# Expert results scattered to token order instead of gathered from expert order

**Profiler page.** One profiled execution on the slowest core, in us unless ns is written; L12 is line 12 of the kernel. 1 busy time (PEld: TensorE's weight loads), 2 busy tenths in 40 slices (PEclk: granted clock), 3 DMA queues, 4 the chain that ended last, 5 costly groups with the idle time before them and its releaser, 6 DMA issues.

```text
span 2732.7 us, 64218 instructions
## 1 busy us (share of the span) xinstructions
PE 2058.7 (75%) x17604; PEld 1336.3 (49%) x17788; DVE 1719.0 (63%) x5052; ACT 1409.8 (52%) x3258; POOL 1128.9 (41%) x1397
## 2 busy tenths in 40 slices
PE   1899999898999947999179988888888882788000
PEld 0355455444555547999135544544455541677000
DVE  3777777777777524343478877877777754444444
ACT  0366666565666615777126655556555661566000
POOL 1112444343433354333533345445454325322776
PEclk9899999999999958999579999999999995899555
DMA  5232234222332032222334333433334303233222
GB/s 147 62 100 66 68 97 104 71 68 80 91 100 69 26 101 61 69 69 66 92 87 116 87 88 107 115 84 91 83 102 111 80 25 109 84 96 94 85 85 80
DMA packets 232254, 233.42 MB, mean 85 GB/s; under 512 B 31324, under 2 KB 211996, under 8 KB 223740
## 3 DMA queue, kind: packets, MB, share of 16 engines
q1 hardware_dynamic: 172608, 176.42, 24.3%
q0 software_dynamic: 17088, 35.03, 4.7%
q10 hardware_dynamic: 42300, 18.78, 2.4%
HBM read 127.76 MB, written 103.42 MB: 85 GB/s over the span
## 4 chain that ended last, share of the span: by engine, by line
PE 43%; DVE 19%; issue 13%; POOL 9%; ACT 6%; DMA 4%; ACTq 3%; SPq 1%; DVEq 1%; another core or an unknown queue 0%; POOLq 0%
PE o_ps L196 7%; DVE neg_max L493 6%; PE m_ps L218 5%; PE s_ps L1363 5%; PE m_ps L1373 5%; PE s_ps L180 5%; POOL last_got_sb L1213 4%; PE m_ps L213 4%; PE s_ps L178 3%; DMA k_stack<-stack_dram 3%; PE misc L238 2%; ACT probs L377 2%; ACTq L1410 1%; PE misc L297 1%; ACT x_hidden L1395 1%
## 5 line engine op out<-in xcount | busy, mean ns | idle before, releaser
L493 DVE TENSOR_REDUCE neg_max<-m_ps 128x1 f32<-128x384 f32 (+3 forms) x1408 | 861.9, 638 | 336.3 <-PE m_ps L218 283.3
L377 ACT ACTIVATE probs<-s_ps 128x1024 f32<-128x1024 f32 (+3 forms) x1024 | 693.5, 702 | 435.5 <-PE s_ps L180 411.6
L218 PE MATMUL m_ps<-k_stack,q_stack 128*128 128x128 bf16 (+3 forms) x1984 | 496.7, 307 | 0.0
L213 PE MATMUL m_ps<-causal_sb,ident_sb 128*128 128x128 bf16 (+2 forms) x1408 | 356.9, 253 | 173.1 <-DVE neg_max L493 106.8
L180 PE MATMUL s_ps<-q_stack,k_stack 128*128 128x384 bf16 (+3 forms) x1928 | 477.4, 299 | 0.0
L178 PE MATMUL s_ps<-ident_sb,causal_sb 128*128 128x128 bf16 x2048 | 412.9, 222 | 36.0 <-ACT probs L377 18.5
L196 PE MATMUL o_ps<-probs,v_aug 128*32 128x512 f32 (+3 forms) x4096 | 382.9, 446 | 0.6
L1200 POOL DMA_INDIRECT sorted_in<-route_rows,route_row x256 | 255.6, 998 | 174.3 <-DVE route_row L1043 107.0
L1395 ACT ACTIVATE x_hidden<-s_ps,x_tile_tail 128x128 f32<-128x128 f32 x828 | 243.7, 367 | 103.0 <-PE s_ps L1363 63.3
L213 PEld LDWEIGHTS m_ps<-causal_sb,ident_sb 128*128 128x128 bf16 x1408 | 138.8, 99 | 318.2 <-DVE neg_max L493 239.0
L1459 POOL COPY x_tile_w<-x_w 128x512 f32 (+1 forms) x278 | 151.1, 544 | 307.6 <-PE s_ps L1363 307.6
(11 more groups left out here) (205 smaller groups left out, 2829.0 us busy)
## 6 DMA issues: line engine op xcount, KB each, us to landing
q_stack<-stack_dram SPq DMA_DIRECT2D x64, 512.0 KB, 7.4
k_stack<-stack_dram SPq DMA_DIRECT2D x64, 512.0 KB, 9.1
stack_dram<-part SPq DMA_DIRECT2D x64, 384.0 KB
x_rows<-sorted_in SPq DMA_DIRECT2D x278, 64.0 KB, 1.8
sorted_out<-x_out ACTq DMA_DIRECT2D x278, 64.0 KB, 1.6
stack_dram<-part SPq DMA_DIRECT2D x64, 256.0 KB
stack_dram<-part SPq DMA_DIRECT2D x64, 128.0 KB
kept_dram<-route_shared SPq DMA_DIRECT2D x16, 256.0 KB, 2.3
```

The lines of the kernel that those rows point to most:

```text
L213: mm(bank[:, :, keys - P:keys], W.ident16[:, :], W.causal[:, :].unsqueeze(1).to_broadcast([P, heads, P]), start=True, stop=False, skip_gro ...
L218: last = mm(bank[:, h - h0, :], A.q_stack[:, nxt, pair, qt * P:(qt + 1) * P], A.k_stack[:, nxt, half, pair, 0:keys], start=False, stop=(h ...
L377: do(A.probs[:, g % 4, :, 0:T - kt * P], W.s_ps[:, 2 * (g % 2):2 * (g % 2) + 2, 0:T - kt * P], ACT.Exp, scale=SCALE).then_inc(A.probs_read ...
L493: v.tensor_reduce(A.neg_max[:, ph, qt, h0:h0 + heads], W.m_ps[:, g % 2, 0:heads * (qt + 1) * P].rearrange("p (h k) -> p h k", h=heads), AX ...
```

**Starting point.**

- median of 3 runs: 2729.49 us
- profiled execution: 2734.48 us, span 2732.7 us
- busy, share of the span: PE 75%, VectorE 63%, ScalarE 52%, GpSimd 41%
- 1110 to 1160 us (experts of layer 0): PE 50.00, VectorE 20.14, ScalarE 38.53, GpSimd 18.96 us of 50
- 2400 to 2450 us (experts of layer 1): PE 40.64, VectorE 24.47, ScalarE 31.93, GpSimd 14.55 us of 50
- 2550 to 2600 us (last collection): PE 0.00, VectorE 24.02, ScalarE 0.00, GpSimd 39.66 us of 50
- gathers, line 1213: 128 of 1033 ns in layer 1's attention, 128 of 1003 ns in the last collection
- the deviation on GpSimd, lines 1263 and 1265: 0.25 us from 2611.32, 1.05 us from 2611.65
- a 512 KB load of q_stack, k_stack, issue to landing: 7.4 us, 9.1 us
- DMA of the busiest slice of the span: 147 GB/s

**Computes.**

```python
# layer 0: 8 experts, width 512          # layer 1: 14 experts, width 256
probs = softmax(flat @ router_w)          # x @ gate_w.T
topw, topi = top_k(probs, 2)              # layer 1 divides the weights by their sum
h = silu(flat @ w1[e] + b1[e])            # gelu in layer 1
y = h @ w2[e] + b2[e]
out = sum over the two chosen e of topw * y[e]
x = x + layernorm(residual + out)         # layer 1 clips to -100..100 before the norm
```

**Patch.**

- A row in `sorted_in` gets two more columns: twice the token's number, in batch order, and the number of its first expert. VectorE writes them next to the row. Padding and spare rows carry numbers behind the real ones.
- In the expert stage VectorE works out, for every slot, the row of `token_out` for each of the 128 results: twice the token's number, plus one if this expert isn't the token's first. GpSimd scatters the 128 rows there. ScalarE's store is gone.
- A collection loads a batch's results with one plain DMA of 512 KB. The gathers, and VectorE's computation of their indices, are gone.
- The copy of the first matrix goes from GpSimd to VectorE. The second matrix and the biases are no longer copied: TensorE, ScalarE and VectorE read them in place at an address from a register, which each of the three reads in every slot.
- The row buffer of the expert stage has eight places instead of four, and the padding rows are prepared on GpSimd before the expert stage.

```diff
 def place (VectorE, per batch)
+        v.tensor_copy(R.rows[:, turn, :, C], W.token[:, bass.ds(b * TT, TT)])
+        v.tensor_copy(R.rows[:, turn, :, C + 1], R.best_f[:, :, 0])
...
-def gather(pool, nc, R, W, b, turn, k, buf=0, bufs=1):
...
-    pool.indirect_dma_start(R.got[buf][:, t, j, :], None, W.sorted_out[0:R.slots * P, :],
-                            bass.IndirectOffsetOnAxis(ap=R.got_row[:, turn, t, j:j + 1], axis=0)
-                            ).then_inc(R.gathered[buf], 16)
...
 def collect_load
     sp.dma_start(R.kept[buf][:, :, :], W.kept[b].rearrange("(t p) c -> p t c", p=P)).then_inc(R.kept_loaded[buf], 16)
+    sp.dma_start(R.got[buf][:, :, :, :], W.token_out[bass.ds(b * (TOP * T), TOP * T), :]
+                 .rearrange("(t p j) c -> p t j c", p=P, j=TOP)).then_inc(R.got_loaded[buf], 16)
...
 def experts_tensor
-            pe.wait_ge(X.tail_ready[i], X.before // 2 + i4 * 2 + (k - 1) // 2 + 1)
+            e = expert_of(pe, R, s - 1)
...
-                          X.tile_tail[:, (k - 1) % 4, f * C:(f + 1) * C],
+                          X.tail[:, bass.ds(e, 1), f * C:(f + 1) * C].rearrange("p a f -> p (a f)"),
...
 def experts_scalar
+            e = expert_of(act, R, s + 1)
...
-                                            bias=X.tile_tail[:, (k + 1) % 4, R.chunks * C + f:R.chunks * C + f + 1])
+                                            bias=X.tail[:, bass.ds(e, 1), R.chunks * C + f])
...
-            nc.scalar.activation(X.tile_tail[:, (k + 2) % 4, :], X.tail[:, bass.ds(e, 1), :]
-                                 .rearrange("p a f -> p (a f)"), ACT.Copy).then_inc(X.tail_ready[k % 2], 1)
...
-            act.dma_start(W.sorted_out[bass.ds((s - 2) * P, P), :], X.out[:, (k - 2) % 4, :]
-                          ).then_inc(X.out_written[(k - 2) % 4], 16)
...
 def experts_vector
-            if k % 2 == 0:
-                e = expert_of(dve, R, s + 2)
...
-                v.tensor_copy(X.tile_tail[:, (k + 2) % 4, :], X.tail[:, bass.ds(e, 1), :]
-                              .rearrange("p a f -> p (a f)")).then_inc(X.tail_ready[k % 2], 1)
+            e = expert(s + 2, k + 2)
+            v.tensor_copy(X.tile_w1[:, i, :], X.w1[:, bass.ds(e, 1), :].rearrange("p a f -> p (a f)")).then_inc(X.w1_ready, 1)
...
+            v.scalar_tensor_tensor(X.ids[:, b:b + 1], X.rows[:, (k - 1) % 8, C + 1:C + 2], W.numbers[:, bass.ds(e, 1)],
+                                   X.rows[:, (k - 1) % 8, C:C + 1], ALU.not_equal, ALU.add)
+            v.tensor_tensor(X.out[:, b, :], W.m_ps[:, (k - 1) % 2, 0:C],
+                            X.tail[:, bass.ds(e, 1), R.chunks * (C + 1):].rearrange("p a f -> p (a f)"),
+                            ALU.add).then_inc(X.out_ready, 1)
...
 def experts_gpsimd
-            nc.gpsimd.tensor_copy(X.tile_w1[:, (k + 2) % 2, :], X.w1[:, bass.ds(e, 1), :]
-                                  .rearrange("p a f -> p (a f)")).then_inc(X.w1_ready, 1)
+        if is_slot(R, s - 1):
+            b = (k - 1) % 4
+            pool.wait_ge(X.out_ready, c)
+            pool.sem_inc(W.passed, 1)
+            pool.indirect_dma_start(W.token_out, bass.IndirectOffsetOnAxis(ap=X.ids[:, b:b + 1], axis=0),
+                                    X.out[:, b, :], None).then_inc(X.out_written[b], 16)
```

More of the change, by code:

```diff
@@ L550, in body @@
         for slot in range(SLOTS):
-            if slot == 0 and has(n + 3) and layer == 1:
-                collect_index(dve, nc, Q, n + 3, turn)
             groups = schedule[slot] if has(n + 1) else []
@@ L698, in body @@
                 scatter(pool, nc, R, W, n - 3, cur, slot - 8)
-            if 1 <= slot <= 8 and has(n + 3) and layer == 1:
-                gather(pool, nc, Q, W, n + 3, turn, slot - 1)
             if slot == 13 and has(n + 3) and layer == 1:
@@ L754, in body @@
         if has(n - 2):
-            b, src = n - 2, R.total[:, :, :] if layer == 0 else R.rows[:, nxt, :, :]
+            b, src = n - 2, R.total[:, :, :] if layer == 0 else R.rows[:, nxt, :, 0:C]
             if layer == 1:
@@ L807 @@
 MAX_E = 14
+ROW = C + 2
 class Routing:
@@ L838, in __init__ @@
             "seen new rank hot_rank row_f row".split())
[L839 to L842, removed]
+        (self.got_stats, self.got_mean_var, self.got_rstd) = (bufs[name] for name in
+            "got_stats got_mean_var got_rstd".split())
+        (self.tiles, self.tiles_i, self.marks, self.table_f, self.table) = (bufs[name] for name in
+            "tiles tiles_i marks table_f table".split())
         (self.pad_row, self.passed, self.table_step, self.counts_full, self.tiles_ready,
@@ L847, in __init__ @@
             "marks_ready table_full table_ready pad_ready".split())
-        self.row_all, self.weight = (sb(name, [P, TILES, TOP]) for name in ("row_all", "weight"))
+        self.weight = sb("weight", [P, TILES, TOP])
         (self.place_step, self.choice_step, self.var, self.rstd_ready, self.eps_added, self.step, self.rows_ready) = (sem(name) for name in
@@ L866, in __init__ @@
                 "nt_ready mix_full sum_ready".split())
-        self.gathered = [ctx.enter_context(nc.semaphore(f"r{layer}_gathered{i}")) for i in range(layer + 1)]
+        self.got_loaded = [ctx.enter_context(nc.semaphore(f"r{layer}_got_loaded{i}")) for i in range(layer + 1)]
         self.kept_loaded = [ctx.enter_context(nc.semaphore(f"r{layer}_kept_loaded{i}")) for i in range(layer + 1)]
@@ L886, in routing_buffers @@
         got=[shared[:, 0:2 * TT, :].rearrange("p (t j) c -> p t j c", j=TOP)], kept=[shared[:, 2 * TT:3 * TT, :]],
-        rows=sb("rows", [P, NB, TT, C]), turned=sb("turned", [P, T]),
+        rows=sb("rows", [P, NB, TT, ROW]), turned=sb("turned", [P, T]),
         square_sum=sb("square_sum", [P, 2, TT]), rstd=sb("rstd", [P, 3, TT]),
@@ L945, in x_norm @@
         for t in range(TT):
-            out = R.rows[:, turn, t, :] if R.layer == 1 else R.normed[:, t, :]
+            out = R.rows[:, turn, t, 0:C] if R.layer == 1 else R.normed[:, t, :]
             last = nc.vector.tensor_scalar(out, A.x[:, b * TT + t, :], A.minus_mean[:, bass.ds(b * TT + t, 1)],
@@ L1033, in place @@
         v, E = nc.vector, R.n
-        step = 4 * b
+        step = 3 * b
         dve.wait_ge(R.ranks_taken, b + 1)
@@ L1042, in place @@
             dve.wait_ge(R.scattered, MOVES * b)
+        v.tensor_copy(R.rows[:, turn, :, C], W.token[:, bass.ds(b * TT, TT)])
+        v.tensor_copy(R.rows[:, turn, :, C + 1], R.best_f[:, :, 0])
         v.tensor_copy(R.row[:, turn, :, :], R.row_f[:, :, :]).then_inc(R.row_ready, 1)
-        v.tensor_copy(R.row_all[:, bass.ds(b * TT, TT), :], R.row_f[:, :, :]).then_inc(R.place_step, 1)
+        v.tensor_reduce(R.new[:, 0:E], R.chosen[:, :, 0:E].rearrange("p t e -> p e t"), AX.X, ALU.add).then_inc(R.place_step, 1)
         dve.wait_ge(R.place_step, step + 3)
-        v.tensor_reduce(R.new[:, 0:E], R.chosen[:, :, 0:E].rearrange("p t e -> p e t"), AX.X, ALU.add).then_inc(R.place_step, 1)
-        dve.wait_ge(R.place_step, step + 4)
         v.tensor_tensor(R.seen[:, 0:E], R.seen[:, 0:E], R.new[:, 0:E], ALU.add).then_inc(R.seen_ready, 1)
@@ L1098, in route_gpsimd_rows @@
     pool.wait_ge(R.rstd_ready, 2 * b + 2)
-    nc.gpsimd.tensor_tensor(R.rows[:, turn, :, :], R.total[:, :, :], spread(R.rstd[:, 2, :], 2, [P, TT, C]),
+    nc.gpsimd.tensor_tensor(R.rows[:, turn, :, 0:C], R.total[:, :, :], spread(R.rstd[:, 2, :], 2, [P, TT, C]),
                             ALU.mult).then_inc(R.rows_ready, 1)
@@ L1122, in route_turn_rows @@
     for t in range(TT):
-        last = nc.tensor.transpose(W.misc[:, t * P:(t + 1) * P], R.rows[:, turn, t, :], W.ident[:, :])
+        last = nc.tensor.transpose(W.misc[:, t * P:(t + 1) * P], R.rows[:, turn, t, 0:C], W.ident[:, :])
     last.then_inc(R.ft_full, 1)
@@ L1292, in __init__ @@
         self.tile_w1 = sb("tile_w1", [P, 2, F])
-        self.tile_tail = sb("tile_tail", [P, 4, R.chunks * C + R.chunks + C])
-        self.rows = sb("rows", [P, 4, C])
+        self.rows = sb("rows", [P, 8, ROW])
+        self.ids = sb("ids", [P, 4], U32)
         self.rows_t = sb("rows_t", [P, 2, P])
@@ L1297, in __init__ @@
         self.out = sb("out", [P, 4, C])
-        (self.weights_loaded, self.turned_full, self.turned_ready, self.up_full, self.w1_ready,
-         self.tail_ready) = (events[name] for name in
-            "weights_loaded turned_full turned_ready up_full w1_ready tail_ready".split())
+        (self.weights_loaded, self.turned_full, self.turned_ready, self.up_full, self.w1_ready) = (events[name] for name in
+            "weights_loaded turned_full turned_ready up_full w1_ready".split())
         (self.hidden_ready, self.down_full, self.out_ready, self.rows_loaded,
@@ L1315, in tile_events, with tile_sweep @@
     events["rows_loaded"] = [sem(f"rows_loaded{i}") for i in range(4)]
-    events["tail_ready"] = [sem(f"tail_ready{i}") for i in range(2)]
     events["out_written"] = [sem(f"out_written{i}") for i in range(4)]
     return events
-def tile_sweep(eng, R, body, ahead):
```

(93 more changed lines are left out.)

72 lines of the change are left out of this document (23 added, 49 removed).

**After the run.** The kernel now needs 1.9% more time.

The changed kernel took 2783.03 us (median of 4 runs, 2780.32 to 2785.12) against 2730.66 us in the same comparison: a ratio of 1.0191, 95% interval 1.0174 to 1.0209. The profiled span grew from 2732.7 to 2778.5 us, by 45.8 us.

What follows compares the result with a forecast made beforehand. The prediction took GpSimd's gathers to bound the last collection, and TensorE, with VectorE about level, the first expert stage. It summed 2729 - 55 - 15 - 10 + 15 to about 2664 us, range 2615 to 2705.

Steps and rivals of the forecast that it cites:

- the term of 15 us for the two expert stages: Both expert stages: VectorE about 1.9 us a slot in the first, 1.5 us in the second; 15 us added.
- The rival that came: Expert stages: register reads and scatters lengthen every slot by 0.5 us, 139 us, about 2790 us; slower: chance 0.05.
- The last collection: Last collection, bound by GpSimd's gathers: with plain loads a batch takes 8.3 us, not 11.73; 55 us less.
- The steady attention of layer 1: Steady second layer: GpSimd loses eight gathers a batch, mostly off the path; 10 us less.
- the start of layer 1: Start of second layer: gathers hold 19.5 us of the chain of waits; a 512 KB load returns perhaps 15 us.

Runs made afterwards that it cites:

- the five edited kernels: Edits of the changed kernel: VectorE without reads 2687.07 us, VectorE with one read a slot 2736.45, TensorE without reads 2762.72, no scatters 2792.46, neither reads 2673.80.

**Why the prediction was wrong.**

**The main cause.** The kernel became 1.9% slower because VectorE, which now copies an expert's first matrix in every slot (a tile of 128 rows of one expert), first has to read the expert's number from the table into a register, and its instructions stand still behind that read: 0.53 us of idle time before every copy, and a second such read in three slots of eight. With VectorE's reads taken out and all else left, scatters and copies included (only the row-number operation became 0.06 us shorter), the kernel took 2687.07 us in place of 2783.03 us, faster than before the change (2728.92 us). The two expert stages together had grown by 121.1 us (35.1 and 86.0); without VectorE's reads they were 31.2 us over their old length. The shorter last collection, 68.0 us less, paid back about half of the growth.

**The account of the expert stages.** Of the 121.1 us, VectorE's second read in a slot takes 46.2 us (14.4 and 31.8 by stage), the first read of each slot 43.7 us (18.2 and 25.5), TensorE's read 17.4 us once VectorE's are gone (2.5 and 14.9), and 13.8 us are left in layer 1, whose cause stays open. The terms are differences between kernels with these reads taken out one after the other, in this order, each stage from one execution; a part of the first (up to 17 us, 0.06 us a slot) belongs to the row-number operation that was shortened with it. A part of the reads' price, whose size no run shows, is TensorE's clock: in layer 1's stage of the changed kernel, after TensorE had waited 0.53 and 0.79 us for two copied matrices, the granted clock fell to 0.74 from 2380 to 2385 us, a mean over both levels (2.4 and 1.2 GHz), and the four matmuls of the first product at 2382.48 took 1.22 us, at 2379.89 0.71. It fell again near 2525 and 2560 us (0.66 and 0.67 over 5 us). Without VectorE's reads it was 1.00 from 2336 to 2550 us.

**The step that failed** is the term of 15 us for the two expert stages; they cost 121.1 us. The prediction gave VectorE one copy and one register read a slot, which came to about 1.9 us a slot in layer 0, level with TensorE, and about 1.5 us in layer 1, and let this run beside TensorE's work. The single prices weren't too small: a read cost 0.53 us of idle time where 0.65 was taken, the copy 0.43 us in layer 0 where 0.61 was. Three other things were wrong. First, the number of reads: the loop forgets the expert of the three slots that lie across its start, and VectorE read 377 times for 278 slots. The 99 second reads cost 0.47 us of stage time each (46.2 us), the 278 first ones 0.16 us (43.7 us). Second, the overlap: VectorE's sum was set beside the slot as if order didn't matter. The engines work in a round: the copied matrix lets TensorE start, TensorE's second product lets VectorE give out the result, and only after that come the next copy of rows, the next read and the next matrix. In a slot of layer 1 with two reads VectorE waited for nobody and still was back at the same copy only after 2.34 us, idle for 1.40 us of them, most of it in the two reads. With one read a slot the wait goes to and fro: with the second reads taken out, VectorE waited 35.9 us for TensorE's second product and TensorE's matmuls 13.1 us for VectorE's result (2370 to 2600 us), and a slot of layer 1 still took 249.9 / 142 = 1.76 us. Third, the prediction named no length of layer 1's slot before the change. By its 142 slots in 195.7 us it was 1.38 us, so VectorE's 1.5 us alone would have added 0.12 x 142 = 17 us, more than the 15 us for both stages.

**Busy shares hid it.** In layer 1's stage (2400 to 2450 us) VectorE was busy 23.70 of 50 us, GpSimd 26.12, TensorE's matmuls 37.36 and its weight loads 27.98, and yet taking out VectorE's reads shortened the stage by 57.3 us, taking out TensorE's by 16.3. The Trainium skill, Perfetto Trace Analysis, section "Identifying the Most-Contended Engine", calls the engine with the highest occupancy the most contended, and judges TensorE by its useful work (MFU) and the busy share of its weight loads instead. By that VectorE would have been passed over here, behind GpSimd and TensorE, and the measurement decides: a register read isn't counted as busy, so what it costs stands as idle time of the engine that makes it.

**Why the same read is cheap on one engine and dear on another.** TensorE read once a slot too. Idle time of TensorE before its second product that no other engine ended came to 0.9 us in layer 0's stage and to 83.7 us in layer 1's (weight loads and matmuls added up, though they overlap: 59.4 and 25.1 us over both stages); taking the read out alone gave 4.0 us in layer 0's stage and 16.3 us in layer 1's. In layer 0 eight matmuls of the first product stand before the read, in layer 1 four, and the read can run while they do. The Trainium skill, Advanced Engine Details and Errata, section "Sequencer Loop", says that the sequencer pushes engine instructions into a queue and starts to execute control instructions itself, in microcode. The trace agrees so far that a read behind 1.06 us of matmuls was hidden and one behind 0.61 us of them was not (0.43 us of idle time at the next weight load); VectorE has a single short copy of 0.28 us before its read. No run changed what stands before a read, so this reason is read from the traces and not shown by a run.

**The rival that came.** The prediction's way to a slower kernel was that register reads and scatters lengthen every slot by 0.5 us, 139 us in all. A slot became 121.1 / 278 = 0.44 us longer. It was the reads: with the scatters replaced by plain stores the kernel took 2792.46 us, no less than with them. The prediction named this mechanism, together with the scatters, and nearly its price, and gave a slower kernel a chance of 0.05.

**What was right.** The last collection: 16 batches at 7.89 us in place of 11.73 us, 61 us, and 68 us less in all where 55 were forecast. The mechanism held too: VectorE's own work stayed at 6.3 us a batch, and its wait for the deviation on GpSimd was 1.58 us. The steady attention of layer 1 became 8.0 us shorter where 10 were forecast for the eight gathers a batch that GpSimd loses; in the five edited kernels, which have the same collection, the stretch was 4 to 6 us shorter than before the change. No run shows that the gathers are the reason.

**What went nowhere: the start of layer 1.** 15 us were forecast from replacing the gathers, which held 19.5 us of the chain of waits there, by a load; the stretch became 0.9 us longer. The load of the first results took their place, and with it another wait. The changed kernel's timeline there, SyncE's queue and VectorE's first sum:

```profile
1340.77 0.40 SPq L785 DMA_DIRECT2D sorted_in<-zeros_sb  x1
...
1341.22 1.27 SPq L786 DMA_DIRECT2D sorted_in<-spare_sb  x1
1342.61 3.21 SPq L791 DMA_DIRECT2D stack_dram<-in_q_rows  x1
1345.87 0.59 SPq L792 DMA_DIRECT2D stack_dram<-in_k_rows  x1
1352.35 0.39 SPq L1251 DMA_DIRECT2D route_shared<-kept_dram  x1
1352.78 0.51 SPq L1252 DMA_DIRECT2D route_shared<-token_out  x1
1356.74 2.31 DVE L1214 SCALAR_TENSOR_TENSOR route_shared<-route_shared,weight 128x128 f32<-128x128 f32 x8 [15.84 <-DMA route_shared<-token_out]
```

The last second product of layer 0 began at 1336.7 us. SyncE then cleared the spare rows, wrote the constant rows, waited for these to land (the kernel has that wait ahead of the load), and only at 1352.78, 16.1 us after that product, issued the load; the sum began at 1356.74, 20.0 us after the product. Before the change GpSimd gathered meanwhile, and the sum began at 1316.71, 14.9 us after the last second product at 1301.8. The load itself is short, 4.0 us to the sum; by these rows its place in SyncE's order costs what it saved. That was read from the two traces; no run moved the load.

**What to carry to other kernels.**

When an operand is read in place at a register address instead of being copied, count the register reads of every engine, in the unrolled loop as it is built, and look at what stands before each in its engine's order: here a read hid behind 1.06 us of matmuls and stood bare behind 0.61 us of them and behind a copy of 0.28 us. Set the result against the dependent round between engines, not against the sum of busy times, and take the period of the round from a count over the whole stage (142 slots in 195.7 us are 1.38 us a slot).

A transfer that becomes cheaper in itself still goes out where its queue's order puts it; look what the queue does ahead of it. Here a load of 4.0 us was issued 16.1 us after the last product.

**What the runs showed that was not expected.**

- A register read cost VectorE 0.53 us before the copy, of which 0.30 us is the load from the table and 0.19 us register arithmetic; TensorE's took 0.30 us for the load and 0.15 us for the longer piece of its arithmetic.
- A scatter of 128 results took GpSimd 1.167 us (median) in layer 0's stage of the changed kernel and 0.957 us in the kernel whose VectorE reads nothing, with VectorE's copies of nearly the same length (0.427 and 0.418 us, median). The other rows that the results go to aren't enough to explain it: with those rows and one VectorE read in every slot the scatter took 1.134 us. Why it differs wasn't tried.
